# Set-up by rows and transposes, spread q/k/v normalisation, and feed-forward's first weights and activations split inside the projection

## The diff under test

- Set-up: the condition and near-node features, and the keys, are computed as rows, in four groups of 32 columns of the array, copied to SBUF and turned back with transposes, in place of 128-column weight loads with 2 or 40 moving columns. The row sums come first, behind a load of their own. The product of condition and weights that fed `row_parts` later is reused. The `Kblk` x `Wq` products use four PSUM banks in place of two. Memsets are in another order.
- Q/k/v: the head rows for the early maxima are loaded chunk by chunk during chunks 1 to 4, not all at the start of chunk 4. Normalisation of the next chunk is spread over the first four steps on VectorE. ORDER moves some `h` and `v` steps, and the maxima start one slot later.
- Attention: TensorE waits for the memsets (`cleared`) ahead of the first sums and not ahead of the first scores.
- Projection and feed-forward: `W1` is four tiles, and its first tile and the first `hs` buffer live through both phases. The first W1 piece is split in the projection's sixth chunk (i = 5) and the first h chunk in its seventh (i = 6), high on ScalarE and low on GpSimd; feed-forward leaves these out, and the first two blocks of its second h chunk are loaded in the projection.

```diff
@@ setup_phase
-            for b in range(B):
-                sp.dma_start(xT20[...]).then_inc(ld_w, 16)          # behind WsT
+            for b in range(B):
+                sp.dma_start(xT20[...]).then_inc(ld_x, 16)          # ahead of WsT
...
-            for j in range(DC):
-                for c in range(DC):
-                    last = mm(pb[0][:, j * B:(j + 1) * B], WsT[:, DC + c, j * P:(j + 1) * P], cond_v[:, c, :], c == 0, c == DC - 1)
-            last.then_inc(cq_done, 1)
-            for j in range(DC):
-                for c in range(DC):
-                    mm(pb[1][:, j * 40:(j + 1) * 40], WsT[:, c, j * P:(j + 1) * P], xT20[:, c]..., c == 0, c == DC - 1)
+            for c in range(DC):
+                for b in range(B):
+                    mm(pb[0][32 * b:32 * b + 32, :], pads[:, COND + c * B + b, :], WsT[:, DC + c, :], c == 0, c == DC - 1)
+                for b in range(B):
+                    last = mm(pb[0][64 + 32 * b:64 + 32 * b + NONGT, :], xT20[:, c, b, :], WsT[:, c, :], c == 0, c == DC - 1)
+            last.then_inc(rows_done, 1)
+            pe.wait_ge(rows_kept, 2)
+            for j in range(DC):
+                last = nc.tensor.transpose(pb[1][:, j * P:(j + 1) * P], rows_a[:, j * P:(j + 1) * P], ident[:])
+            last.then_inc(cols_done, 1)
...
-            for d in range(2):
-                for j in range(DC):
-                    for c in range(DC):
-                        last = mm(pb[3][:, (d * DC + j) * 40:(d * DC + j + 1) * 40], WkT[:, d, c, j * P:(j + 1) * P],
-                                  sf20[:, c, :], c == 0, c == DC - 1)
+            for c in range(DC):
+                for n in range(4):
+                    last = mm(pb[3][32 * n:32 * n + 32, :], sf20[:, c, n // 2, :], WkT[:, n % 2, c, :], c == 0, c == DC - 1)
             last.then_inc(kt_done, 1)
+            pe.wait_ge(kt_kept, 1)
+            for j in range(DC):
+                last = nc.tensor.transpose(pb[4][:, j * P:(j + 1) * P], rows_b[:, j * P:(j + 1) * P], ident[:])
+            last.then_inc(kt_cols, 1)
             pe.wait_ge(ld_q, 32)
             pe.wait_ge(K_ready, 1)
+            g_banks = (4, 5, 1, 2)
             for n in range(16):
-                if n >= 2:
-                    pe.wait_ge(G_ready, n - 1)
+                if n >= 4:
+                    pe.wait_ge(G_ready, n - 3)
...
-                    last = mm(pb[4 + n % 2][:, k * 2 * GM:(k + 1) * 2 * GM], Wq[...], Kblk[...], True, True)
+                    last = mm(pb[g_banks[n % 4]][:, k * 2 * GM:(k + 1) * 2 * GM], Wq[...], Kblk[...], True, True)
...
-            for c in range(DC):
-                for b in range(B):
-                    q, e = slice(32 * b, 32 * b + 32), slice(64 + 32 * b, 96 + 32 * b)
-                    last = mm(pb[0][q, :], pads[:, COND + c * B + b, :], WsT[:, DC + c, :], c == 0, c == DC - 1)
-                    if c == 0:
-                        mm(pb[0][e, :], one3[:], rows_in[:], True, True)
+            for b in range(B):
+                last = mm(pb[5][64 + 32 * b:96 + 32 * b, :], one3[:], rows_in[:], True, True)
@@ qkv_phase
-        ORDER = [("q", 0), ("q", 1), ("v", 0), ("q", 2), ("h", 0), ("q", 3), ("h", 1), ("v", 1), ("q", 4), ("h", 2), ("q", 5),
-                 ("v", 2), ("h", 3), ("q", 6), ("q", 7), ("v", 3)]
+        ORDER = [("q", 0), ("q", 1), ("v", 0), ("q", 2), ("q", 3), ("h", 0), ("v", 1), ("h", 1), ("q", 4), ("h", 2), ("q", 5),
+                 ("h", 3), ("v", 2), ("q", 6), ("q", 7), ("v", 3)]
...
+            def load_heads(i):
+                at = slice(i * 512, (i + 1) * 512)
+                for x in (q_stored[0], q_stored[1], q_stored[2], q_stored[3]):
+                    sp.wait_ge(x, 16 * 2 * (i + 1))
+                for r in range(3):
+                    sp.dma_start(raw(first_q[r * HD:(r + 1) * HD, :, at]), q_v[(0, 0, 1)[r], :, :, at]).then_inc(heads_loaded, 16)
+                    sp.dma_start(raw(first_k[r * HD:(r + 1) * HD, :, at]), k_v[(0, 1, 0)[r], :, :, at]).then_inc(heads_loaded, 16)
...
-                if i == HEADS:
-                    ...                                   # all twelve head loads here
                 for e, (kind, j) in enumerate(ORDER):
+                    if e == 3 and 1 <= i <= HEADS:
+                        load_heads(i - 1)
...
+            def norm_behind(e, i, s):
+                if e == 0:
+                    row_stats(i, s, (0, 1))
+                elif e == 1:
+                    row_stats(i, s, (2, 3))
+                    variances(i)
+                elif e == 2:
+                    factors(i)
+                    normal(i, s, (0, 1))
+                elif e == 3:
+                    normal(i, s, (2, 3))
...
-                if before(i, NCH - 1):
-                    norm(i + 1, 1 - s)                    # ahead of the chunk's steps
                 for e, (kind, j) in enumerate(ORDER):
...
+                    if before(i, NCH - 1):
+                        norm_behind(e, i + 1, 1 - s)      # behind step e
@@ attention_phase
                 at = turns_of[n]
                 pe.wait_ge(exp_done, at - 2)
+                if n == 0:
+                    pe.wait_ge(cleared, U)
...
-            pe.wait_ge(cleared, U)
@@ proj_phase, ScalarE
+                    if i == 5:
+                        if c == 0:
+                            act.wait_ge(first_w1, 16)
+                        nc.scalar.activation(W1[:, 0, c, :], stage[:, c, :], ACT.Identity).then_inc(first_hi, 1)
+                    if i == 6:
+                        if c == 0:
+                            act.wait_ge(first_h, 16)
+                        nc.scalar.activation(hs[:, 0, c, :], scaled[:, c, :], ACT.Identity).then_inc(first_hi, 1)
@@ proj_phase, GpSimd
+                if i in (5, 6):
+                    out, src = (W1, stage) if i == 5 else (hs, scaled)
+                    for c in range(DC):
+                        pool.wait_ge(first_hi, (i - 5) * DC + c + 1)
+                        nc.gpsimd.tensor_tensor(out[:, 1, c, :], src[:, c, :], out[:, 0, c, :], ALU.subtract).then_inc(first_lo, 1)
@@ mlp_phase
-        W1 = m.sb("W1", [P, 2, DC, MLP], F32R)
+        W1 = [keep["m_W1"]] + [m.sb(f"W1{i}", [P, 2, DC, 512], F32R) for i in range(1, 4)]
-        hs = [m.sb(f"hs{i}", [P, 2, DC, 512], F32R) for i in range(2)]
+        hs = [keep["m_hs"], m.sb("hs1", [P, 2, DC, 512], F32R)]
...
-            h_high(0, 0, 0)
-            h_high(0, 0, 1)
-            split_high(0)
-            h_high(0, 0, 2)
-            h_high(0, 0, 3)
             split_high(1)
...
-                if j == 0:
-                    pe.wait_ge(h_lo, i * 4 + 4)
+                if j == 0 and at_least(i, 1):
+                    pe.wait_ge(h_lo, i * 4)
```

More of the change, by code:

```diff
@@ L145, in setup_phase @@
         vp = WsT[:, DC + 1, :]
+        rows_b = mod_rows[0]
         pb = [m.ps(f"pb{i}") for i in range(8)]
@@ L230, in _ @@
             nc.scalar.activation(e_cond[:], col("cond", 0, B * DC), ACT.Exp, scale=-1.0).then_inc(e_ready, 1)
-            for n in range(3):
+            act.wait_ge(rows_done, 1)
+            act.wait_ge(cleared, 7)
+            nc.scalar.activation(rows_a[96:96 + NONGT, :], pb[0][96:96 + NONGT, :], ACT.Identity).then_inc(rows_kept, 1)
+            act.wait_ge(row_done, 1)
+            nc.scalar.activation(row_parts[0:64, 0, part(0)], rows_a[0:64, :], ACT.Identity).then_inc(row_hi, 1)
+            nc.scalar.activation(row_parts[64:P, 0, part(0)], pb[5][64:P, :], ACT.Identity).then_inc(row_hi, 1)
+            for n in (1, 2):
                 act.wait_ge(row_done, n + 1)
@@ L248, in _ @@
         def _(pool):
-            nc.gpsimd.memset(VB[:], 0.0).then_inc(cleared, 1)
-            nc.gpsimd.memset(Kblk[:], 0.0).then_inc(cleared, 1)
-            nc.gpsimd.memset(raw(r4[:]), 0.0).then_inc(r4_cleared, 1)
[L252 to L258, removed]
+            for i, (tile, value) in enumerate(((ones[:], 1.0), (pads[:], 0.0), (one3[:], 0.0), (one3[:, 0:1], 1.0), (sf20[:], 0.0),
+                                               (rows_a[64:P, :], 0.0), (rows_a[0:64, :], 0.0), (Kblk[:], 0.0), (VB[:], 0.0))):
+                if i:
+                    pool.wait_ge(cleared, i)
+                nc.gpsimd.memset(tile, value).then_inc(cleared, 1)
+            pool.wait_ge(cleared, 9)
+            nc.gpsimd.memset(raw(r4[:]), 0.0).then_inc(r4_cleared, 1)
+            pool.wait_ge(ld_w, 16)
             for b in range(B):
@@ L300, in _ @@
             link(last)
+            dve.wait_ge(cleared, 8)
             for r in range(HPC):
@@ L303, in _ @@
                 src = kt[r * HD:(r + 1) * HD].rearrange("p d j (b m) -> p (d j) b m", m=NONGT)
-                last = nc.vector.tensor_copy(dst, src)
+                last = nc.vector.tensor_scalar(dst, src, SCALE, None, ALU.mult)
             last.then_inc(K_ready, 1)
+            g_banks = (4, 5, 1, 2)
             for n in range(16):
@@ L440, in _ @@
                     b, d = n // 2, n % 2
```

(61 more changed lines are left out.)

134 lines of the change are left out of this document (73 added, 61 removed).

## What the kernel has to compute

```python
# layer 0 (per direction d): kv = self_feat[:, :20]
q_exp = where(row_zero[..., None], 0.0, q[:, None, :])
self_feat = concatenate([v, q_exp], -1) @ W_self.T + b_self
qh = self_feat @ Wq[d].T + bq[d];  kh = kv @ Wk[d].T + bk[d]
aff = where(mask, qh.kh / sqrt(dh), NEG) + label_bias
output += softmax(aff) @ kv, through Wout[d], + bout[d]
x = v + relu(output)
# layer 1
shift_msa, scale_msa, gate_msa, shift_mlp, scale_mlp, gate_mlp = split(silu(time_emb) @ Wt + bt, 6)
h = layernorm(x, g1, be1) * (1.0 + scale_msa) + shift_msa
x = x + gate_msa * attention(h, Wqkv, bqkv, Wproj, bproj)      # 16 heads of 32, 2048 keys
h = layernorm(x, g2, be2) * (1.0 + scale_mlp) + shift_mlp
x = x + gate_mlp * (gelu(h @ W1 + b1) @ W2 + b2)
```

## The kernel as it stood

| | before |
|---|---|
| median of 3 runs | 3301.62 us (3296.03 to 3301.97) |
| profiled execution, its own time | 3298.79 us |
| its span | 3296.7 us |
| mean granted TensorE clock | 0.982 |
| TensorE busy | 3167.4 us (96%) |
| VectorE busy | 1948.7 us (59%) |
| ScalarE busy | 1569.3 us (48%) |
| GpSimd busy | 1621.4 us (49%) |

### One profiled run, no edit

One profiled execution on the slowest core, in us unless ns is written; L12 is line 12 of the kernel. 1 busy time (PEld: TensorE's weight loads), 2 busy tenths in 40 slices (PEclk: granted clock), 3 DMA queues, 4 the chain that ended last, 5 costly groups with the idle time before them and its releaser, 6 DMA issues. The chain is left out here.

```text
span 3296.7 us, 44393 instructions
## 1 busy us (share of the span) xinstructions
PE 3167.4 (96%) x16788; PEld 2161.6 (66%) x16788; DVE 1948.7 (59%) x3352; ACT 1569.3 (48%) x2887; POOL 1621.4 (49%) x808
## 2 busy tenths in 40 slices
PE   7899989899999999999999999999979799999998
PEld 5688878777555555555555555555437688888887
DVE  2478764465878778778787787787436322222221
ACT  0122224333666666666666666666645432222222
POOL 2366530000878878778788788787763000000000
PEclk9999989999999999999999999999989899999999
DMA  5143324634767766768667677667467421111100
GB/s 197 53 136 99 125 77 175 196 126 147 189 164 172 185 157 149 180 153 202 162 152 175 164 173 184 155 151 180 112 181 272 163 74 42 42 42 41 42 20 13
DMA packets 198866, 446.93 MB, mean 136 GB/s; under 512 B 65871, under 2 KB 87631, under 8 KB 167942
## 3 DMA queue, kind: packets, MB, share of 16 engines
q1 hardware_dynamic: 140006, 250.23, 22.4%
q0 software_dynamic: 18432, 134.23, 20.5%
q10 hardware_dynamic: 40224, 59.78, 7.7%
HBM read 157.39 MB, written 84.44 MB: 73 GB/s over the span
## 5 line engine op out<-in xcount | busy, mean ns | idle before, releaser
L1380 DVE TENSOR_REDUCE heads_mx<-att_pM 128x1 f32<-128x512 f32 x1960 | 1200.9, 680 | 323.7 <-PE att_pM L1428 322.7
L1365 ACT ACTIVATE att_prob<-att_pS 128x512 f32<-128x512 f32 x2048 | 1047.4, 618 | 349.0 <-PE att_pS L1477 340.7
L1298 POOL TENSOR_TENSOR att_acc<-att_acc,att_prob 128x2048 f32<-128x2048 f32 x224 | 1036.0, 4625 | 204.6 <-ACT att_prob L1365 193.2
L1445 PE MATMUL att_pO<-att_prob,att_V 128*32 128x512 f32 x4096 | 497.4, 603 | 0.0
L1477 PE MATMUL att_pS<-heads_q,heads_k 98*128 98x512 f32 x1024 | 424.3, 414 | 5.8 <-POOL att_ks L1257 5.8
L1477 PE MATMUL att_pS<-att_qs,att_ks 98*128 98x512 f32 x1024 | 424.6, 419 | 2.3 <-ACT att_prob L1365 2.1
L1428 PE MATMUL att_pM<-att_ks,att_qs 96*128 96x512 f32 x1024 | 408.3, 399 | 0.0
L2010 PE MATMUL mlp_pu<-mlp_hs,mlp_W 128*128 128x512 f32 x1536 | 370.5, 390 | 12.4 <-POOL mlp_hs L1953 12.4
L1428 PE MATMUL att_pM<-heads_k,heads_q 96*128 96x512 f32 x936 | 374.5, 400 | 0.0
L2010 PEld LDWEIGHTS mlp_pu<-mlp_hs,mlp_W 128*128 128x128 f32 x1536 | 289.4, 188 | 73.0 <-POOL mlp_hs L1953 12.8
L1940 ACT ACTIVATE mlp_tu<-mlp_pu,keep_cols 128x512 f32<-128x512 f32 x128 | 88.3, 690 | 503.8 <-PE mlp_pu L2010 503.8
(11 more groups left out here) (242 smaller groups left out, 3751.2 us busy)
## 6 DMA issues: line engine op xcount, KB each, us to landing
att_gathered<-att_prob POOLq DMA_DIRECT2D x128, 1024.0 KB, 8.1
att_gathered<-att_prob SPq DMA_DIRECT2D x64, 1024.0 KB, 6.5
qk_d<-graph_LW SPq DMA_DIRECT2D x64, 512.0 KB, 2.8
heads_q<-qk_d ACTq DMA_DIRECT2D x21, 512.0 KB
heads_k<-qk_d ACTq DMA_DIRECT2D x21, 512.0 KB
att_qs<-qk_d ACTq DMA_DIRECT2D x21, 512.0 KB, 7.1
att_ks<-qk_d ACTq DMA_DIRECT2D x21, 512.0 KB, 10.5
gat_xT<-in_xT SPq DMA_DIRECT2D x32, 256.0 KB, 3.3
```

Of the source, the lines that this page charges most:

```text
L1298: nc.gpsimd.tensor_tensor(acc[half][:], old[:], new[:], ALU.add).then_inc(added, 1)
L1365: nc.scalar.activation(prob[step % PR][:, c, :], pS[at % 3][:], ACT.Exp, scale=SCALE).then_inc(exp_done, 1)
L1380: nc.vector.tensor_reduce(mx[:, q // 4, q % 4:q % 4 + 1], bank(at)[:], AX.X, ALU.max).then_inc(m_read, 1)
L1445: last = nc.tensor.matmul(pO[c * HD:(c + 1) * HD, :], V[g % 2][:, mt, (c // 2) * HD:(c // 2 + 1) * HD], prob[step % PR][:, c, :], start=mt ...
```

## On the chip

Change in run time: -0.4%.

| | before | after |
|---|---|---|
| median of 6 runs each | 3298.68 us (3290.63 to 3301.97) | 3285.04 us (3280.42 to 3290.67) |
| ratio to before, 95% interval | | 0.996 (0.9949 to 0.9971) |
| profiled execution, its own time | 3298.79 us | 3287.45 us |
| its span | 3296.7 us | 3285.6 us |
| mean granted TensorE clock | 0.982 | 0.982 |

A forecast was written before the change was run, and what follows sets the result against it. TensorE, busy 96% of the span, was taken as the bound, so only its idle places or dropped work pay: 26.5 + 18.5 + 3.2 + 8.4 - 0.6 = 56 us, so 3301.6 - 56 = 3246 us, range 3236 to 3258 (8 in 10).

The forecast's parts named there:

- TensorE's idle places: Whole kernel: TensorE is busy 96% of the span, so the change pays only where it idles or work falls away.
- Set-up, forecast 26.5 us: Set-up: row products in column groups, four banks, fewer condition and bias products and earlier Wt loads save net 26.5 us.
- The chain of short products: Set-up: both short products through by 26 us, so weight loads bind Kblk and Wq products at 28, not 49.35; 21 us gone.
- The four banks: Set-up, Kblk x Wq products: four PSUM banks in place of two bring 12.89 us to about 9, saving 4 us.
- 1.5 us were forecast as net gain: Set-up, later part: condition and bias products fall to one pair, about 3.5 us; later Wt loads give back 2 us.
- Q/k/v, forecast 18.5 us: Q/k/v: head rows loaded in parts and normalisation spread over four steps shorten the maxima's waits; 18.5 us with clock gain.
- both terms: Q/k/v: 14.5 of 16.1 us of waits regained, and 4 us more because TensorE's granted clock does not fall.
- Attention's start, forecast 3.2 us: Attention: first scores no longer wait for the memset; of 5.83 us idle some 3.2 go, the stage switch stays.
- Feed-forward's start, forecast 8.4 us: Feed-forward: with piece and chunk already split, TensorE can begin with the stage, 8.4 us earlier.
- Projection, forecast -0.6 us: Projection: the extra ScalarE copies cost perhaps 0.6 us.
- Feed-forward, forecast 0: Feed-forward, first to last product: no gain or loss forecast, 0 us.
- The clock as the strongest rival: Whole run: fewer idle stretches drop granted clock from 0.982 to 0.96, busy time grows some 70 us, about 3315 us; slower 0.02.

## Review

### Why the kernel is 13.6 us faster, and not 56

By the two traces the change won 13.6 us in set-up, 10.7 in q/k/v and 8.3 at the start of feed-forward, 32.6 us in all, and gave 7.2 us back in projection, 8.0 in feed-forward and 3.7 in attention; with 2.3 us of the graph stage, whose code did not change, and 0.3 at the end the two spans differ by 11.1 us, and the medians of the runs by 13.6. The largest misses against the forecast of 56 us are 12.9 us in set-up, 8.0 in feed-forward, 7.8 in q/k/v, 6.9 in attention and 6.6 in projection. The last part of the change, the early split of the first W1 piece and h chunk, is itself a loss of 6.9 us between these traces (8.3 won at feed-forward's start, 7.2 and 8.0 lost). With projection and feed-forward put back as before, the stretch from projection's first product to feed-forward's last was 3.2 us shorter and the kernel took 3275.5 us, against 3285.0 with the whole change; the rest of that difference lies in stages whose code is the same.

**That TensorE's idle places bound the kernel.** Right. It is busy for 96% of the span, and each gain lies in a wait that is gone or in work that fell away. What the sum lacked was the price of the same work elsewhere.

**Set-up, forecast 26.5 us, measured 13.6.** The first step that failed. The chain of short products was to be through by 26 us, so that the load of Wsn would bind the Kblk x Wq products at 28. That load landed at 26.9 us, but the products began at 37.0, behind VectorE's last step on Kblk: 12.4 us won of 21. The largest piece is one that no row of the kernel before shows: four VectorE products of two SBUF tiles over 40 columns took 5.16 us, of which 4.5 went by in the second, until GpSimd's 128x2048 subtraction ended. With that subtraction put behind them they took 0.53 us and the Kblk x Wq products began 4.9 us earlier. The Trainium skill, "SBUF — State Buffer", section "Who interferes with whom", says that a VectorE instruction with two inputs in SBUF contends with a GpSimd instruction that reads SBUF; the trace agrees, and it shows the size, a wait until the GpSimd instruction ends. In the kernel before, the matching VectorE products began at 30.3 us, when the subtraction had ended at 27.4, so they could not meet it. The rest is read from the trace alone: the keys' products ran for the most part at half clock and took 5.98 us (3.64 at full clock, with the subtraction moved), and the first row products took 5.0 us for 24, half the pace of the last ones, and so ended about 2.5 us late by estimate. The four banks were sized right, 12.89 us to 8.93. Behind them 1.5 us were forecast as net gain and 2.7 lost: the Wt products wait 4.39 us for a load that is issued at 49.5 us and that the shortened work ahead of them no longer covers, and then run at half clock, 6.55 us where they took 3.84.

**Q/k/v, forecast 18.5 us, measured 10.7.** The mechanism was right and both terms too large. The wait for the head rows, 8.9 us, is gone. Of VectorE's 7.2 us ahead of the maxima only 1.9 went, and the transposes wait for VectorE seven times inside the stage, 2.3 us in all, where they did not before. The waits fell from 17.3 to 8.8 us, 8.5 in place of the 14.5 forecast. That leaves 2.2 us for the faster clock in place of 4: the stage's mean granted clock rose from 0.95 to 0.98, and TensorE's busy time in it fell from 311.4 to 308.8 us. Whether the spread normalisation or the new order of steps made the new waits was not isolated.

**Attention's start, forecast 3.2 us, measured none.** The wait for the memset was real, and the idle time ahead of the first score is 3.7 us shorter, but it hid another wait. The copy that the first sums need is issued 23 us after the stage's start, behind 16.2 us that SyncE spends on issuing four loads of Wproj, so TensorE then stood 5.0 us for ScalarE, which stood for that copy. With the old wait put back that one was gone, and the stage took 1630.5 us, no more than the 1631.4 to 1636.3 of the kernels with the early start.

**Feed-forward's start, forecast 8.4 us, measured 8.3.** Right, mechanism and size: the first product waits 4.05 us for the phase switch, where it waited 12.40.

**Projection, forecast -0.6 us, measured -7.2.** The forecast priced the added copies on ScalarE and not the order on GpSimd. There the low parts of W1, each behind a ScalarE copy, stood ahead of low parts that the projection's own products need. TensorE waited four times, 3.6 us, and ran 6.8 us at half clock, some 3.4 us more. With the added parts one chunk later on GpSimd the projection took 135.1 us, as before the change, and the kernel 3272.7 us.

**Feed-forward, forecast 0, measured -8.0.** The step that the forecast did not have. The kept tiles begin 2016 bytes over a multiple of 2048, and the other weight and activation tiles 1536. A product that pairs a kept tile with one of the others starts 233 ns after the last, not 226.7, with no wait and the clock at 1.00. With both kept tiles moved by 480 bytes, and nothing else, every group came to 226.7 ns and feed-forward to 698.3 us from 705.9; the kernel took 3273.5 us. My first reading of it, that the tiles missed a 64-byte boundary, fell: moved by 32 bytes, feed-forward still took 704.3 us. The Trainium skill, "SBUF — State Buffer", section "Who interferes with whom", gives TensorE one read port for the moving operand and an independent one for weight loads, by which it would not matter how the two tiles lie to each other; here the measurement decides otherwise, and what in the chip links them is open.

**The clock as the strongest rival.** The forecast's way to a slower kernel was a mean granted clock of 0.96. It stayed 0.982, as it was argued: the clock fell behind waits. But neither did it rise: the time at half clock moved to other stages and did not shrink, about 116 us in either kernel. In q/k/v it fell from 30.8 to 13.8 us; in set-up, where the granted clock was 1.00 throughout, it is 13.7 us now, in two stretches that set in during TensorE's new waits of 6.3 and 4.4 us.

What stays open: no kernel had the moved tiles and the later GpSimd parts together, so that their gains add up, some 15 us by the lengths of the two stages, was not tried. The q/k/v terms, the slow first row products and the Wt load were read from the trace and not varied.

### What to carry to other kernels

When work is moved into an earlier stage to fill a wait, price three things besides its engine time: what stands behind it in the order of the engine that takes it (here 7 us), where its tiles land relative to the operands that they will be paired with (8 us), and which wait the removed one was hiding (all of the 3.2 us forecast). A sum of waits that end is an upper bound, as the next releaser is often only some us later: ask the trace before for the second-latest input of each. Compare the lengths of stages whose code did not change; a stage that is 1% longer with no idle time and a full clock points at its operands.

### What the runs showed of the hardware

- The distance between starts of 128x512 fp32r products depends on where the weight tile and the moving tile begin in SBUF: 226.7 ns where both begin 1536 over a multiple of 2048 bytes, 233 where one begins there and the other at 2016, 233 (moving tile) or 229 (weight tile) where that one begins at 1984 and the other at 1536, and about 229 with both at 2016. Not the place as such: tiles moved by 480 bytes, which cover nearly the same region, ran at full speed. A weight tile's four blocks of 128 columns begin 512 bytes apart, and with the tile at 1536 all ran at 226.7, so what counts is the place within 512 bytes or less; how far it can be narrowed was not tried.
- A VectorE product of two SBUF tiles that takes 0.2 us alone (four took 0.53) took 4.5 us beside GpSimd's 128x2048 subtraction, and a group of four `tensor_scalar` from SBUF to SBUF went from 1.31 to 4.39 us when the subtraction was moved onto it. A `tensor_tensor` pair with one input in PSUM took 0.56 us with and without it.
- SyncE needed 16.23 us to issue four loads of 256 KB at the start of attention, 13.94 of them for the first, with eight loads of 512 KB issued just ahead; the next copy, for which ScalarE came to wait, went out behind them.
